# The last stage's output stores move from SyncE's queue to ScalarE's queue

## The diff under test

The two stores of each pair, with their waits for VectorE's tiles, leave SyncE's step and are issued by ScalarE in a loop of its own. SyncE keeps the wait for the stores of pair q - 1 and the loads of pair q + 2. Buffers, semaphores and the other engines' programs stay as they were.

```diff
             def step(r, c):
                 q = RING * r + c
-                for img in range(2):
-                    sp.wait_ge(out_ready, (2 * q + img + 1) * IMG_TILES)
-                    sp.sem_inc(passed, 1)
-                    b = 2 * q + img
-                    dst = out_img[b, :, :] if isinstance(b, int) else out_img[bass.ds(b, 1), :, :].rearrange("a p n -> p (a n)")
-                    sp.dma_start(dst, x3_in[c][:, img, :]).then_inc(out_stored[c], 16)
                 if not isinstance(q, int) or 1 <= q < PAIRS + 1 - RING:
 
                     sp.wait_ge(out_stored[(c - 1) % RING], 32 * (r + (c - 1) // RING + 1) + OUT_BASE)
...
         def scalar_e(act):
-            pass
+            def step(r, c):
+                q = RING * r + c
+                for img in range(2):
+                    act.wait_ge(out_ready, (2 * q + img + 1) * IMG_TILES)
+                    act.sem_inc(passed, 1)
+                    b = 2 * q + img
+                    dst = out_img[b, :, :] if isinstance(b, int) else out_img[bass.ds(b, 1), :, :].rearrange("a p n -> p (a n)")
+                    act.dma_start(dst, x3_in[c][:, img, :]).then_inc(out_stored[c], 16)
+
+            with act.Fori(0, FULL) as r:
+                for c in range(RING):
+                    step(r, c)
+            for q in range(RING * FULL, PAIRS):
+                step(q // RING, q % RING)
```

## The computation

```python
x = x + L0_conv(ln_c(x)); t = tokens(x); t = t + L0_ffn(ln_t(t)); x = image(t)
x = x + L1_conv(ln_c(x)); t = tokens(x)
# L1_ffn(ln_t(t)): choose per expert, pool, run the expert's two layers -> out, topv, flat_idx
weighted = jnp.einsum('beo,bke->bkeo', out, topv).reshape(Bn, K * E, O)
outputs = jnp.zeros((Bn, Sn, O)).at[jnp.arange(Bn)[:, None], flat_idx].add(weighted)
return image(t + outputs)
```

## Where the time went without the edit

| what | value |
|---|---|
| time, median of 3 runs | 5387.83 us (5381.35 to 5387.9) |
| the profiled execution's own time | 5399.58 us |
| its span in the trace | 5397.7 us |
| busy: TensorE matmul / VectorE / ScalarE / GpSimd | 83% / 76% / 34% / 43% of the span |
| the queue of all SyncE transfers (q1) | 925.41 MB, 51.6% of 16 transfer engines' span |
| stage e, first VectorE operation to the end | 4999.6 to 5397.7 us |

### Profiler output for the unedited kernel

How to read it: one execution, slowest core, us unless ns; L and a number is a source line. 1 busy time by engine, 2 the same in 40 slices (tenths; PEclk the granted TensorE clock), 3 DMA queues, 4 the chain that set the end, 5 groups by cost and what they waited for, 6 DMA issues and landing times. The chain is left out here.

```text
span 5397.7 us, 79869 instructions
## 1 busy us (share of the span) xinstructions
PE 4500.9 (83%) x17745; PEld 2651.8 (49%) x17745; DVE 4083.7 (76%) x12816; ACT 1834.7 (34%) x4139; POOL 2305.7 (43%) x3490
## 2 busy tenths in 40 slices
PE   8999999999999999999788477677677777755777
PEld 4444444444444444444333166666566666642333
DVE  8999999999999999999777466676676667761443
ACT  2222222222222222222166355555455555540000
POOL 3333333333333333333200077777777777750000
PEclk9999999999999999999889688888888888877666
DMA  2333333333333333333399955555555555549899
GB/s 74 108 111 89 109 107 93 109 104 96 107 92 108 107 93 108 106 94 107 106 374 398 365 194 167 165 195 196 164 168 190 197 170 169 184 132 392 327 413 372
DMA packets 508306, 939.09 MB, mean 174 GB/s; under 512 B 68720, under 2 KB 202288, under 8 KB 491504
## 3 DMA queue, kind: packets, MB, share of 16 engines
q1 hardware_dynamic: 503280, 925.41, 51.6%
q0 software_dynamic: 4608, 9.45, 0.7%
HBM read 496.94 MB, written 437.78 MB: 173 GB/s over the span
## 5 line engine op out<-in xcount | busy, mean ns | idle before, releaser
L541 PE MATMUL psum<-basis,herm 128*128 128x512 f32 x4608 | 2148.1, 593 | 0.0
L541 PEld LDWEIGHTS psum<-basis,herm 128*128 128x128 f32 x4608 | 820.2, 191 | 738.3 <-issue 672.5
L697 DVE SCALAR_TENSOR_TENSOR basis<-z,basis 128x512 f32<-128x512 f32 x1792 | 1127.9, 676 | 0.0
L592 ACT ACTIVATE z<-psum 128x512 f32<-128x512 f32 x256 | 152.9, 597 | 1938.7 <-PE psum L527 1938.7
L618 POOL TENSOR_TENSOR var_eps<-moments,eps_t 128x4 f32<-128x4 f32 x256 | 140.9, 550 | 1340.7 <-DVE moments L675 891.5
L620 POOL TENSOR_TENSOR rstd<-var_eps,minus_half 128x4 f32<-128x4 f32 x512 | 680.3, 1329 | 40.2
L1036 PE MATMUL psum<-band,blur_in 128*128 128x320 f32 (+4 forms) x2944 | 660.4, 378 | 1.7 <-ACT blur_in L1064 1.7
L1064 ACT ACTIVATE tokens<-psum,shift_t,root_t 128x128 f32<-128x128 f32 x1024 | 386.3, 460 | 723.2 <-POOL shift_t L1129 585.2
L1036 PEld LDWEIGHTS psum<-band,blur_in 128*128 128x128 f32 x2944 | 541.1, 209 | 113.2 <-issue 18.3
L996 PE MATMUL psum<-ident,x_ring 128*128 128x128 f32 x2048 | 338.2, 305 | 233.3 <-ACT tokens L1064 109.6
L670 DVE BATCH_NORM_STATS2 sub_stats<-psum 128x6 f32<-128x128 f32 x2048 | 452.1, 283 | 3.2 <-PE psum L558 1.7
(11 more groups left out here) (134 smaller groups left out, 5601.3 us busy)
## 6 DMA issues: line engine op xcount, KB each, us to landing
chunk<-wx_dram SPq DMA_DIRECT2D x40, 2048.0 KB, 19.6
x_in<-in_x_dram SPq DMA_DIRECT2D x256, 256.0 KB, 3.0
x_dram<-x SPq DMA_DIRECT2D x256, 256.0 KB, 2.1
rstd_rows<-rstd_dram SPq DMA_DIRECT2D x256, 256.0 KB, 3.6
wx_dram<-wx SPq DMA_DIRECT2D x32, 2048.0 KB, 6.6
y_dram<-chunk SPq DMA_DIRECT2D x32, 2048.0 KB, 18.8
x_ring<-x_dram SPq DMA_DIRECT2D x256, 256.0 KB, 3.0
y_ring<-y_dram SPq DMA_DIRECT2D x32, 2048.0 KB, 11.9
```

The source lines that it names most:

```text
L541: mm = pe.matmul(p_conv[c % 2][:], herm[:, k, :], basis[:, c % 2, k, :], start=(k == 0), stop=(k == DEG))
L697: dve.scalar_tensor_tensor(basis[:, k, d, :], z2[:, k, :], float(CENTRE[d]), basis[:, k, d - 2, :], ALU.subtract, ALU.mult).then_inc(basis ...
```

## Timing with the edit

About level: a run takes 0.22% more time than it did.

The kernel with the change takes 5393.57 us (median of 20 runs, 5384.57 to 5397.29) against 5380.6 us (median of 20 runs, 5370.56 to 5387.9) for the kernel before. The ratio is 1.0022 with a 95% interval of 1.0015 to 1.0029: a small loss, 13 us by the medians and 8 to 16 us by the interval.

The account below looks back on a forecast made before the run. The prediction took the transfers, not TensorE, to set the pace in the last stage, at 411 GB/s. It summed 5387.8 + 0 (steady stretch) + 0 (head) + 1 (tail) = 5389 us, range 5370 to 5401.

Parts of the forecast that it names:

- The steady stretch: Full stretch of the last stage: 10.5 MB per pair at 411 GB/s, 25.5 us, before and after; change 0.
- the 10 us that the prediction guessed: In the full stretch: SyncE issues a pair's loads perhaps 10 us sooner, which only lengthens their wait until landing.
- The head: Start of the last stage: nothing moves, as the first store still waits for its eight tiles; change 0.
- The tail term: End of the stage: pair 14's stores compete with the last loads, 2 to 5 us, partly won back; +1 in total.
- The rival for slower: Over 350 full us, mixed reads and writes run at 388 GB/s, not 411: 21 us, 5409 us; slower by over 0.2%: 0.17.
- The sum: Whole kernel: 5387.8 + 0 + 0 + 1 = 5389 us.
- The last pair's 24.4 us of matmuls: End of the kernel: TensorE's last 24.41 us, at a granted clock of 0.50, follows unchanged.

## Afterwards

### Why the prediction was right in its range and wrong in one term

**The main cause.** The kernel lost 13 us by the medians, mostly because the last pair's loads landed 10 us later, behind stores that had been behind them. On one queue the loads of the last pair (pair 15) were ahead of the two stores of the pair before it (pair 14, 4.2 MB), so 3.2 to 3.3 MB of these stores moved after the last load had landed, while TensorE multiplied the last pair. On two queues they run beside the last loads and are through before the loads are, and nothing is left to move while TensorE works. The last load landed 10.1 and 10.3 us later in two pairs of traces with equal heads (the stage's first 96 matmuls, those of pairs 0 to 2, took equally long). Moving only these two stores of 32 to the second queue cost a ratio of 1.0019 (1.0010 to 1.0028), nearly all of the change's 1.0022 (1.0015 to 1.0029); putting only these two back left 1.0008 (0.9999 to 1.0017). Issuing the last loads still earlier on one queue, ahead of the stores of pair 13 too, moved their landing about 9 us the other way and the time to 0.9990 (0.9981 to 0.9999).

**The steady stretch was read rightly.** The prediction said that the transfer engines are full there and that the same bytes take the same time. They moved 413 GB/s before and 412 after, although loads landed at a median of 33.0 us after issue instead of 26.5 and stores at 11.5 instead of 15.0: an earlier issue into full engines was waiting, no more. The loads went out sooner by less than the 10 us that the prediction guessed: the last one about 5 us (312.8 us after the first store of the stage instead of 317.6, in two traces with equal heads). The Trainium skill says of such queues (DMA: Bandwidth & Descriptors, "Issuing engines are not separate DMA queues") that transfers issued by several engines share the same 16 transfer engines and interleave, and the two rates agree with it.

**The head was put at nothing.** With only the stores of the first three pairs moved, the ratio was 1.0010 (1.0000 to 1.0019), and a trace of it lost 2.2 us ahead of pair 5, and none behind it, against a one-queue trace with an equal head. So a small cost there is likely, and its size is not settled.

**The tail term was mis-sized.** The prediction named the right mechanism and put "up to 10.2 us of stores" on it, then expected 2 to 5 us, "partly won back by overlap of reads and writes", and a sum of +1 us. The runs showed that all of pair 14's stores went ahead of the last landing, which came 10 us later, and that no higher rate won anything back. That 10 us is also what 4.2 MB take at 411 GB/s (10.2 us) is in part coincidence: by the last landing 3.1 and 3.3 MB more had been moved than before, 7.6 and 8.1 us at that rate, since about 1 MB of these stores had gone ahead even on one queue. Most of the rest can be the transfer engines running empty just ahead of the later landing, where their shares leave about 3 and 2 of the last 7 us idle; before, they were full up to the landing and beyond it. The stores of pair 14 had time enough to go in: even in the kernel before their issue began 10 us before the last load landed (5339.5 and 5349.9 us in one trace). In the kernel after, the second of them was issued at 5347.2 us, 23.5 us behind the last load, and landed by 5359.0 us, 8 us ahead of it. The Trainium skill describes why a newer store need not wait (DMA: Bandwidth & Descriptors, "Queues, rings and completion order": each transfer engine alternates between the queues that have work); these landing times agree, and the order of single packets was not read.

**The rival for slower was the wrong one.** It had mixed reads and writes fall from 411 to 388 GB/s, 21 us. The rate did not fall (413 and 412 GB/s). The 388 GB/s were also no rate of full engines: they came from 10 us in which the engines were busy for 0.92, which makes 422 GB/s at a share of 1.

**The sum was right in part by luck.** The forecast of 5389 us started from 5387.8 us, three runs of before; twenty runs gave 5380.6. So the number 5393.57 lies 4.6 us from the forecast while the change in time, 13 us, is 12 us from the +1 forecast: a start that was 7 us too high covered more than half of the miss. By the ratio, 1.0022, the outcome is slower by over 0.2%, to which the prediction gave 0.17; the interval (1.0015 to 1.0029) also reaches into "within 0.2%", to which it gave 0.60. The last pair's 24.4 us of matmuls, taken as fixed, were the slow case, with the granted clock at 0.50 to their end: they took 19.3 us in the other trace of before, where the clock was at 1.00 from about 15 us after their start.

**What is left.** With pair 14's two stores put back on the first queue and all others on the second, a trace shows a last stage 6.4 us longer than before, and only 1.5 us of it is a later landing of the last load. For the rest, pairs land in twos, pair 14 comes late (21 us of idle time ahead of it instead of 6), and pair 15 waits for pair 14's matmuls although its loads are there. By the timing this is 4 us with an interval that reaches zero, so its size is not settled.

### What to carry to other kernels

With the transfer engines full, the second queue added no rate here (413 and 412 GB/s); it changed who goes first. Look at the last loads on the path to the end and at which stores may still go out while the last compute runs. Here two stores that overtook the last loads put the landing off by 10 us, and left behind them they moved under the last matmuls, at no cost (about 7.3 us of transfers beside 19.25 us of matmuls). Before splitting queues by direction, ask what the one queue's order was protecting; here a small gain (0.10%, interval 0.01 to 0.19) lay in moving more stores behind the last loads on the same queue.

### What the runs showed of the hardware that was not expected

The granted TensorE clock at the head of the stage rose at different times in the same program. TensorE had stood for 56 us and ran at 0.50 of full speed (the 1.2 GHz level); in one trace of the kernel before it was at 1.00 (2.4 GHz) 15 us after its first matmul, in another after about 25 us, and the kernel after showed both as well. The first 96 matmuls took 40.75 or 46.24 us before and 40.63 or 46.26 us after, and the landing of the last load moved with it, 346.2 or 352.1 us before and 356.5 or 362.2 us after. So one trace of each kernel could have added 6 us to the change or hidden 6 us of it; only pairs of traces with equal heads showed the 10 us cleanly.
